# Masked attention with fp32 query and key rows kept on chip in four row groups of TensorE

## What was changed

Queries and keys are projected with weights padded to 32 columns for each head (16 of them used, from the second on), so that each projection of 128 columns gives four heads in four row groups, as fp32 and on chip. The first row of each group in the keys is one, and takes the maximum; another row carries the mask, with 1e-20 where a key is masked. The attending goes through `attend_groups`, whose score matmuls read all 32 rows of a group here, most of the padding being zero. The splitting, the stores to device memory and the loads of rows fall away, and `attend_heads` with them. Norm, weight turning and projection share one block, and all engines' work starts after all weight and mask loads.

```diff
-def attend_heads(k, name, pairs, q_rows, k_rows, V, O, woT, bo, mask_row=None):
...
 def attend_groups(k, name, QA, KA, V, O, woT, bo, halves):
 
     nc = k.nc
     HQ, NQ, LEAD, ROUNDS = 4, 4 * B, 2, 8
-    R, W17 = 18, HD + 1
+    W17 = HD + 1
+    RM, R = (W17, W17 + 1) if halves else (32, 32)
     LATE = (B - 1) * GT
     (place_full, place_free, st_done, exp_done, padded, mixed, o_kept, cleared, ones_made, biased, o_step,
...
-                rows = slice((2 * pair + n) * 32, (2 * pair + n) * 32 + W17)
+                rows = slice((2 * pair + n) * 32, (2 * pair + n) * 32 + RM)
...
-    PIECES = 3
-    PAIRS = [(0, 0), (0, 1), (0, 2), (1, 0), (1, 1), (2, 0)]
-    qd = nc.dram_tensor("m_q_rows", (len(PAIRS), HD, H, N), BF16, kind="Internal").ap()
-    kd = nc.dram_tensor("m_k_rows", (len(PAIRS), HD, H, N), BF16, kind="Internal").ap()
...
+    HQ = 4
+        WoT = k.sbuf("m_WoT", [P, NC, D], FP32, es)
+        QA = k.sbuf("m_QA", [P, HQ, N], FP32, es)
+        KA = k.sbuf("m_KA", [P, HQ, N], FP32, es)
...
+            padded = {w: k.sbuf(f"m_{w}P", [P, NC, H, 32], FP32, inner) for w in ("Wq", "Wk")}
...
+            loads = [(W[w][:], inp["L2_xattn_" + w].rearrange("(j p) d -> p j d", p=P)) for w in ("Wv", "Wk", "Wq", "Wo")]
+            loads.append((mask_few[:], mask_v.rearrange("(p t) -> p t", p=P)))
+            loads.append((mask[:], mask_v.rearrange("(a n) -> a n", a=1).partition_broadcast(P)))
...
-            layer_norm(k, "m")
-            turn_weights(k, "m_w", loaded, jobs)
...
-                for which, dst in ((0, qd), (1, kd)):
-                    for c in range(NC):
-                        for half in range(2):
-                            tokens = slice(half * N // 2, (half + 1) * N // 2)
-                            sp.wait_ge(split, (which * NC + c) * NG + (half + 1) * NG // 2)
-                            store_rows(sp, dst, PAIRS, which, c, tokens,
-                                       lambda n: pieces[:, n, which, c, tokens], stored)
-                sp.wait_ge(stored, 16 * 2 * NC * 2 * len(PAIRS))
+                sp.wait_ge(tiny_made, 1)
+                sp.wait_ge(marked, 4)
+                for j in range(HQ):
+                    sp.dma_start(keep[j * 32 + HD + 1:j * 32 + HD + 2, :].rearrange("a (p t) -> a p t", t=NT),
+                                 tiny[:]).then_inc(rows_in, 16)
...
+                for w in ("Wk", "Wq"):
+                    pool.memset(padded[w][:], 0.0).then_inc(zeroed, 1)
...
+            def project(pe, which, n):
+                b, hq = n // HQ, n % HQ
+                w, src, bank, made, kept = (("Wq", k.XNT, pq, made_q, kept_q), ("Wk", k.CTXT, pk, made_k, kept_k))[which]
+                if n >= 2:
+                    pe.wait_ge(kept, n - 1)
+                if which == 0 and hq == 0:
+                    pe.wait_ge(xn_copied, NC * (b + 1))
+                for c in range(NC):
+                    ins = pe.matmul(bank[:, n % 2, :],
+                                    padded[w][:, c, hq * HQ:(hq + 1) * HQ, :].rearrange("p h w -> p (h w)"),
+                                    src[:, c, b * S:(b + 1) * S], start=c == 0, stop=c == NC - 1)
...
+                pe.wait_ge(*loaded)
+                for n, w in enumerate(order):
+                    if n >= 2:
+                        pe.wait_ge(w_kept, n - 1)
+                    for c in range(NC):
+                        for j in range(NC):
+                            ins = pe.transpose(pt[:, n % 2, (c * NC + j) * P:(c * NC + j + 1) * P],
+                                               W[w][:, j, c * P:(c + 1) * P], k.ident[:])
+                    ins.then_inc(w_turned, 1)
+                pe.wait_ge(w_kept, 4)
+                for t in range(12):
+                    value_tile(pe, t, WvT, pvv, v_made, v_kept, k.CTXT)
+                for n in range(2):
+                    project(pe, 1, n)
+                for n in range(NG * NC):
+                    rows_turn(pe, n)
+                for n in range(2, 16):
+                    project(pe, 1, n)
+                    project(pe, 0, n - 2)
+                for n in range(14, 16):
+                    project(pe, 0, n)
+                for t in range(12, NT):
+                    value_tile(pe, t, WvT, pvv, v_made, v_kept, k.CTXT)
...
+                    if w in padded:
+                        act.copy(padded[w][:, :, :, 1:HD + 1].rearrange("p c h i -> p (c h) i"),
+                                 pt[:, n % 2, :].rearrange("p (m i) -> p m i", i=HD)).then_inc(w_kept, 1)
...
+                for n in range(16):
+                    b, hq = n // HQ, n % HQ
+                    act.wait_ge(made_q, n + 1)
+                    act.activation(QA[:, hq, b * S:(b + 1) * S], pq[:, n % 2, :], ACT.Identity,
+                                   bias=marks[:, 1:2]).then_inc(kept_q, 1)
...
+                by_group = k.ident[:].rearrange("p (j w) -> p w j", w=32)
+                v.tensor_reduce(marks[:, 0:1], by_group[:, 0, :], AX.X, ALU.add).then_inc(marked, 1)
+                v.tensor_reduce(marks[:, 1:2], by_group[:, HD + 1, :], AX.X, ALU.add).then_inc(marked, 1)
+                v.tensor_scalar(tiny[:], mask_few[:], 0.0, 1e-20, ALU.is_equal, ALU.mult).then_inc(tiny_made, 1)
+                v.wait_ge(marked, 2)
+                v.tensor_tensor(marks[:, 2:3], marks[:, 0:1], marks[:, 1:2], ALU.add).then_inc(marked, 1)
+                row_statistics(v, None if k.stats_made else k.X, k.stats, work, xn_ready, lnstep, var_ready, root_ready)
+                v.tensor_scalar(keep[:], mask[:], 0.0, marks[:, 0:1], ALU.not_equal, ALU.max).then_inc(marked, 1)
...
+                    v.scalar_tensor_tensor(out=KA[:, hq, b * S:(b + 1) * S], in0=pk[:, n % 2, :], scalar=marks[:, 2:3],
+                                           in1=keep[:, b * S:(b + 1) * S], op0=ALU.add, op1=ALU.mult).then_inc(kept_k, 1)
...
-            attend_heads(k, "m", PAIRS, qd, kd, V, O, WT["Wo"], bo, mask_row)
-            project_last(k, "m", O, WT["Wo"])
+        O = k.XNT[:].rearrange("p c (t d) -> p (c t) d", d=D)
+        attend_groups(k, "m", QA, KA, V, O, WoT, bo, False)
+        project_last(k, "m", O, WoT)
```

More of the change, by code:

```diff
@@ L1185, in _ @@
             dve_out(v, NQ - 1)
-def store_rows(sp, rows, pairs, which, c, tokens, piece, stored):
-    for r, pair in enumerate(pairs):
-        dst = rows[r, :, c * P // HD:(c + 1) * P // HD, tokens].rearrange("d h n -> h d n")
-        sp.dma_start(dst, piece(pair[which])).then_inc(stored, 16)
 def project_last(k, name, O, woT):
@@ L1248, in masked_attention @@
     inp = k.inputs
-    PIECES = 3
-    PAIRS = [(0, 0), (0, 1), (0, 2), (1, 0), (1, 1), (2, 0)]
-    qd = nc.dram_tensor("m_q_rows", (len(PAIRS), HD, H, N), BF16, kind="Internal").ap()
-    kd = nc.dram_tensor("m_k_rows", (len(PAIRS), HD, H, N), BF16, kind="Internal").ap()
     names = ("Wq", "Wk", "Wv", "Wo")
+    HQ = 4
     with ExitStack() as es:
-        WT = {w: k.sbuf(f"m_{w}T", [P, NC, D], FP32, es) for w in names}
+        WoT = k.sbuf("m_WoT", [P, NC, D], FP32, es)
         bo = k.sbuf("m_bo", [P, D], FP32, es)
@@ L1257, in masked_attention @@
         V = k.sbuf("m_V", [P, NT, H, HD + 1], FP32, es)
-        mask_row = k.sbuf("m_mask_row", [1, B, S], BF16, es)
+        QA = k.sbuf("m_QA", [P, HQ, N], FP32, es)
+        KA = k.sbuf("m_KA", [P, HQ, N], FP32, es)
         with ExitStack() as inner:
             W = {w: k.sbuf(f"m_{w}", [P, NC, D], FP32, inner) for w in names}
-            loads = [(W[w][:], inp["L2_xattn_" + w].rearrange("(j p) d -> p j d", p=P)) for w in names]
+            WvT = k.sbuf("m_WvT", [P, NC, D], FP32, inner)
+            padded = {w: k.sbuf(f"m_{w}P", [P, NC, H, 32], FP32, inner) for w in ("Wq", "Wk")}
+            mask = k.sbuf("m_mask", [P, N], I32, inner)
+            mask_few = k.sbuf("m_mask_few", [P, NT], I32, inner)
+            tiny = k.sbuf("m_tiny", [P, NT], FP32, inner)
+            keep = k.sbuf("m_keep", [P, N], FP32, inner)
+            marks = k.sbuf("m_marks", [P, 3], FP32, inner)
+            XN = k.sbuf("m_xn", [P, NT, D], FP32, inner)
+            work = k.sbuf("m_ln_work", [P, 6, NT], FP32, inner)
+            mean, var, root, rstd = (work[:, j, :] for j in range(4))
+            mask_v = inp["mask_Bx1x1xS2_ik0"].rearrange("b x y s -> (b x y s)")
+            loads = [(W[w][:], inp["L2_xattn_" + w].rearrange("(j p) d -> p j d", p=P)) for w in ("Wv", "Wk", "Wq", "Wo")]
+            loads.append((mask_few[:], mask_v.rearrange("(p t) -> p t", p=P)))
+            loads.append((mask[:], mask_v.rearrange("(a n) -> a n", a=1).partition_broadcast(P)))
@@ L1262, in masked_attention @@
             loads.append((bo[:], inp["L2_xattn_bo"].rearrange("(a d) -> a d", a=1).partition_broadcast(P)))
-            jobs = [(WT[w][:].rearrange("p c d -> p (c d)"),
-                     [W[w][:, j, c * P:(c + 1) * P] for c in range(NC) for j in range(NC)]) for w in names]
             loaded = start_loads(k, "m_w", loads)
-            layer_norm(k, "m")
```

(144 more changed lines are left out.)

273 lines of the change are left out of this document (removed).

## The computation

```python
def _L2_xattn_ref(values, keys, query, mask, Wq, Wk, Wv, Wo, bo):
    v = _split_heads(values @ Wv.T)
    k = _split_heads(keys @ Wk.T)
    q = _split_heads(query @ Wq.T)
    energy = jnp.einsum('bhqd,bhkd->bhqk', q, k)
    energy = jnp.where(mask == 0, jnp.float32(1e-20), energy)
    attention = jax.nn.softmax(energy / jnp.sqrt(jnp.float32(HEAD_DIM)), axis=3)
    out = jnp.einsum('bhqk,bhkd->bhqd', attention, v)
    out = out.transpose(0, 2, 1, 3).reshape(B, Sq, E)
    return out @ Wo.T + bo
```

## Where the time went without the edit

| What | Value |
|---|---|
| Median of 3 runs | 2248.21 us |
| Profiled execution, its own time and its span | 2247.27 us, 2245.6 us |
| Masked attention: first weight load issued | 1155.65 us from the span's start |
| Its mask load issued | 1172.34 us |
| Its row maxima (the tile `m_ring`) are at work | from the slice 1250 to 1275 us to the slice 1500 to 1525 us |
| Row maxima taken from 1325 to 1450 us | 147, with 16 for a group of four heads |
| TensorE, VectorE, ScalarE busy over the whole span | 74%, 52%, 30% |

### Its profile

One profiled execution on the slowest core, in us unless ns is written; L12 is line 12 of the kernel. 1 busy time (PEld: TensorE's weight loads), 2 busy tenths in 40 slices (PEclk: granted clock), 3 DMA queues, 4 the chain that ended last, 5 costly groups with the idle time before them and its releaser, 6 DMA issues. The chain is left out here.

```text
span 2245.6 us, 24076 instructions
## 1 busy us (share of the span) xinstructions
PE 1662.0 (74%) x7935; PEld 1017.2 (45%) x7940; DVE 1178.8 (52%) x1995; ACT 681.1 (30%) x1162; POOL 424.0 (19%) x386
## 2 busy tenths in 40 slices
PE   4667753878788835999966499994899693049997
PEld 3566642567122433666533122244455463026665
DVE  3899966745999533111254488864312356741111
ACT  2000003313477535222224056653222231012221
POOL 0434403012200003411131100000000260013332
PEclk8888876989699957999988599997899895569999
DMA  4000010000000062111134712102000213204441
GB/s 134 0 0 0 0 40 0 0 22 1 1 1 1 1 232 69 44 44 47 43 94 167 172 29 59 28 1 52 0 0 0 68 49 96 74 19 113 112 112 19
DMA packets 109041, 109.34 MB, mean 49 GB/s; under 512 B 35392, under 2 KB 90496, under 8 KB 108704
## 3 DMA queue, kind: packets, MB, share of 16 engines
q1 hardware_dynamic: 99184, 90.37, 13.5%
q0 software_dynamic: 9776, 17.93, 3.7%
HBM read 79.67 MB, written 28.31 MB: 48 GB/s over the span
## 5 line engine op out<-in xcount | busy, mean ns | idle before, releaser
L860 DVE TENSOR_REDUCE m_m<-m_ring 128x1 f32<-128x512 f32 x256 | 157.4, 683 | 16.4 <-PE m_ring L729 14.2
L835 ACT ACTIVATE m_PT<-m_pst 128x1024 f32<-128x1024 f32 x128 | 127.9, 1024 | 123.2 <-PE m_pst L776 123.2
L1131 DVE TENSOR_REDUCE r_mx<-r_ring 128x2 f32<-128x1024 f32 x128 | 151.7, 1219 | 11.3 <-PE r_ring L1009 8.8
L1107 ACT ACTIVATE r_PT<-r_pst 128x512 f32<-128x512 f32 x256 | 136.2, 607 | 66.5 <-PE r_pst L1055 66.4
L729 PE MATMUL m_ring<-m_KA,m_QA 97*128 97x512 bf16 x256 | 95.9, 424 | 53.1 <-DMA m_QA<-m_ones 43.3
L467 POOL TENSOR_TENSOR h_prod<-h_QX,h_CT 128x1536 f32 x16 | 103.7, 6486 | 135.5 <-PE h_pS L533 109.8
L3112 DVE TENSOR_TENSOR ee_y<-ee_py,e_b 128x256 f32<-128x256 f32 x32 | 13.6, 425 | 217.4 <-PE ee_py L3054 217.4
L549 PE MATMUL h_pU<-ident,h_prod 128*128 128x128 f32 x512 | 91.1, 362 | 46.5 <-DVE h_prod L493 46.5
L2251 DVE TENSOR_TENSOR ce_av<-ce_gl,ce_pu 128x512 f32<-128x512 f32 x40 | 27.5, 688 | 181.7 <-ACT ce_gl L2219 181.7
L467 DVE TENSOR_TENSOR h_prod<-h_QX,h_CT 128x2560 f32 (+1 forms) x16 | 113.8, 7119 | 0.6 <-DVEq L505 0.6
L3054 PE MATMUL ee_py<-e_W,ee_hid 128*128 128x256 f32 x512 | 112.6, 381 | 1.2 <-ACT ee_hid L3090 0.8
(11 more groups left out here) (668 smaller groups left out, 3355.7 us busy)
## 6 DMA issues: line engine op xcount, KB each, us to landing
e_W<-in_L_ffn_W_dram SPq DMA_DIRECT2D x16, 1024.0 KB, 9.7
m_q_rows<-m_pieces SPq DMA_DIRECT2D x24, 256.0 KB
m_k_rows<-m_pieces SPq DMA_DIRECT2D x24, 256.0 KB
m_QA<-m_q_rows SPq DMA_DIRECT2D x16, 384.0 KB
m_KA<-m_k_rows SPq DMA_DIRECT2D x16, 384.0 KB
c_results_by_slot<-ce_ys SPq DMA_DIRECT2D x40, 128.0 KB, 1.7
c_Wg<-in_L_ffn_Wg_dram SPq DMA_DIRECT2D x1, 4096.0 KB, 14.5
c_Wu<-in_L_ffn_Wu_dram SPq DMA_DIRECT2D x1, 4096.0 KB, 24.6
```

Source lines behind the costliest of these rows:

```text
L835: act.activation(PT[:, p, j, :, :].rearrange("p a s -> p (a s)"), pst[:, n % 2, :], ACT.Exp, scale=0.25).then_inc(exp_done, 1)
L860: v.tensor_reduce(m[:, Q % 2, n % 4, n // 4:n // 4 + 1], bank(at), AX.X, ALU.max).then_inc(ring_free, 1)
L1107: act.activation(PT[:, kc, j, :], pst[:, n % 3, :], ACT.Exp, scale=0.25).then_inc(exp_done, 1)
L1131: v.tensor_reduce(mx[:, Q % 2, qt, 2 * pair:2 * pair + 2], ring[:, at % 2, :, :], AX.X, ALU.max).then_inc(place_free, 1)
```

## On the chip

The kernel now needs 1.4% more time.

The kernel takes 2279.18 us (median of 4 runs, 2277.64 to 2280.07), before 2248.57 us (2245.80 to 2251.83): a ratio of 1.0135, 95% interval 1.0117 to 1.0152, so 31 us slower. The profiled span is 2275.9 us for 2245.6.

A forecast was written before the change was run, and what follows sets the result against it. It took attending to be close to VectorE's pace before and TensorE-limited after. Lead 21, groups 210 and end 29 made 260 us, as long as before; with 3 us won at the start it predicted 2246 us, range 2208 to 2300.

The forecast's parts named there:

- 260 us for attending: Attend part of masked attention after the change: 21 us, 210 us and 29 us, as long as before.
- lead of 21 us: Start of masked attending: 16 rounds before the steady groups, put at 21 us.
- 14 groups of 15 us: Steady masked attending: four heads take 8 rounds and 4 mixes of 0.98, turns 1.4, waiting about 2; 210 us in all.
- 29 us for the last two groups and the tail: End of masked attending: the last two groups and tail, put at 29 us.
- a start 3 us earlier: Before masked attending: with all loads awaited first, attending starts near 1257 us, 3 us won.
- row groups run side by side in fp32: Masked attending: fp32 row groups overlap as fp32 column groups do, where four matmuls of 512 columns take 1.05 us.
- overlap in pairs only: Slower case in masked attending: 8 x 0.9 us more for each of 16 groups, 115 us, about 2360 us; slower overall 0.39.
- TensorE becomes the limit: Masked attending: TensorE needs 15 us per four heads against 11.1 us for VectorE.
- 2275 us, for 17 us a group: Slower case in masked attending: a smaller shortfall in overlap, 17 us per group, gives 2275 us; slower overall 0.39.
- doubled projections: Before masked attending: padded weights add 32 fp32 matmuls of 0.44 us each, 28 us.
- about 40 us of standstill: Before masked attending: TensorE's wait while bf16 pieces go to memory and back, 40 us, is removed.

## Looking back

### Why the prediction was wrong

It forecast 2246 us, no difference that shows: 260 us for attending, as long as before, made of a lead of 21 us (the 16 rounds of row maxima ahead of the first score of the second kind), 14 groups of 15 us and 29 us for the last two groups and the tail, and a start 3 us earlier. It came to 2279.18, 31 us slower: the stage began attending 14.2 us sooner after its first load, but then took 304.1 us up to the next stage's first load (before 263.7), 44 more than forecast. All three terms were too low, the tail by most.

**The main cause.** Fp32 score matmuls make TensorE the limit. With the rows in fp16 and all else as after the change, the kernel took 2184.57 us, 94.6 us less, and 65 us less than the 2249.56 of the kernel before beside it. So the rest of the change gains 65 us, and the fp32 matmuls take 95. A round, two scores and two maxima side by side, took 1.07 us in fp32 and 0.33 in fp16; a group of four heads 16.00 us, 10.77 in fp16, 13.80 before the change. Those 2.2 us over the 12 steps from the first output to the 13th make 26.5 us; the 14.2 us won ahead of attending are given back at its two ends (2.9 in the lead, 5.6 up to the first output, 5.6 after the 13th).

**Right: row groups run side by side in fp32.** This was inferred from fp16 row groups and fp32 column groups; four fp32 matmuls in four row groups did start within 0.02 us, and a round of four took 1.07 us where two scores alone took 1.05. The way that was feared, overlap in pairs only and 2360 us, did not come. The Trainium skill, "TensorE: Matmul & The Clock Gate", section "Why this matters for your kernels", says that matmuls over few rows run concurrently when each lands in a row group of its own; this trace agrees, at 1.07 us a round of four.

**Right: TensorE becomes the limit; too low: 15 us for a group.** The sum was 8 rounds and 4 mixes of the values of 0.98 each, turns (transposes of the maxima and of the output) of 1.4 and 2 us of waiting. Measured: rounds of 1.07, mixes of 0.98, turns of 1.2 together, which is 8.6 + 3.9 + 1.2 = 13.7, and 2.3 of waiting. The waits are of two kinds: a round behind a round waits for an exponential, and a round behind a turn for VectorE to free a ring place. Exponentials of a quarter of the columns took 0.39 us off a group, maxima over a quarter of the keys 0.72, both 1.44. At 14.56 us it was then still above the 13.80 of before. The 14 groups took 224.9 us in place of 210: 15 of the miss, 10 of them by rounds of 1.07 for 0.98. The forecast had also named 2275 us, for 17 us a group; that this lies near the measured time is luck, as a group took 16.

**Wrong: 21 us for the lead.** That is 1.3 us a round, close to the 1.22 of VectorE's reduction for two heads. TensorE projected at a granted clock of 1.00 (2.4 GHz) up to 1250 us, then stood still for 0.72 us between blocks and 1.30 us for VectorE, and from 1258 to 1282 us the clock was 0.50 (1.2 GHz), so that a matmul's record took 1.06 us in place of 0.59: the lead took 27.2 us, 6 of the miss. Where VectorE reduced a quarter of the keys, the second pause was 0.51 us, the clock stayed at 1.00 and the lead took 14.2 us. How much of that is the clock and how much the shorter reductions themselves was not measured apart.

**Wrong: 29 us for the last two groups and the tail.** This is the largest term that was mis-sized: from the first score of the 15th group to the next stage's first load it took 52.0 us, 23 of the miss. It was priced below two ordinary groups of 15, and no reason was given. The kernel before could have told: between the same marks it took 44.3 us, so 15 of the 23 were in its trace already, and 7.7 came with the change; even with the rows in fp16 it took 42.1. Its 14 groups took 195.1 us there, so "as long as before" came of groups priced 15 us above before and a tail priced 15 below; with 44.3 for the tail the same sum gives 275 us and a kernel of about 2261. Read only up to the last output, the stretch took 36.7 us before and 44.6 after, both above 29 too.

Why the last two groups are not cheap is in the trace of the kernel after. They have no maxima, but the maxima had run beside the scores for nothing, and what stands in their place, projections of the rows already done, fills the whole array: 1.92 us for two tiles, after the 1.05 of two scores and not beside them. The 14th output came 20.05 us after the 13th and the 15th 21.83 after that, where the steps were 16.00 till then; before the change these two took 15.40 and 15.52, after steps of 13.80.

**The start was undervalued.** Attending was to begin at 1257 us; it began at 1251.5, though the stage began 2.9 us later. The doubled projections ran at full clock without a gap, in place of about 40 us of standstill. This 5.5 us goes against the 44. Another 6.5 us of the 44 did not lengthen the kernel against the forecast: it let attending end at 1520 us before the change, where the next stage's first load came at 1526.5.

**A shape that cost nothing.** Reading all 32 rows of a group, zeros for many of them, is no cost: with 18 rows in place of 32, nothing else changed, the kernel took 2318.80 us at the least. In the execution traced, the longest, the granted clock was 0.50 from 1300 to 1600 us, with TensorE never idle; why is not shown.

### What to carry to other kernels

When a scheme moves from one stage to another with a wider type, take the borrowed stage's pace engine by engine: here VectorE's part carried over (10.77 us a group once the rows were fp16 again), TensorE's did not (16.00 in fp32), and the question is which of the two is longer. Price the stretches at the ends of a pipeline by what stands in the queue there, and first read what they take in the kernel before: here 29 us were put down where its trace had 44.3. Work that filled the array had to be added to matmuls that used only some of its row groups (1.92 after 1.05 us), while work in the other row groups was almost free (1.07 us for four matmuls, 1.05 for two). And look at how a stage begins: here pauses of 0.72 and 1.30 us at its head were followed by half clock for some 30 us, right behind dense work.

### What the runs showed of the hardware that was not expected

Two kernels that differ only in how many rows of a row group the fp32 score matmuls read got different clocks: from 1300 to 1500 us it was 1.00 with 32 rows and 0.50 with 18, TensorE busy all the time in both traces. With 18 rows it stayed at 0.50 up to 1600 us in the execution traced, which took 2442.69 us; the shortest took 2318.80. No trace shows the clock of the shorter ones by stretch, so what ends the low clock there stays open, and so does why the rows matter. Fp16 matmuls of 17 and 18 rows in the rotary stage of the kernel after had a granted clock of 0.86 to 1.00 from 600 to 775 us.
